# Small quadrant products regrouped between the large products of a Strassen-Winograd kernel

## What was changed

In an even pair TensorE's order around the small products was

    P1, p1 p5, P2, p2 p6, low-rank a_ps, P4, p7, low-rank c_ps, p3, P5, p4, low-rank b_ps, ...

and becomes

    P1, p1 p5 p2 p6, P2, low-rank a_ps, P4, low-rank c_ps, p7 p3 p4, P5, low-rank b_ps, ...

(P for the large products.) p6 and p4 go to the second half of d_ps, and not over the first. Three additions of 256 columns on VectorE become four, of 512, 256, 256 and 512 columns, and the orders of VectorE and ScalarE follow.

```diff
@@ tensor, even_pair
                 small_product(c_ps, 1, S1_, 0, t1_parts, True)
-                pe.wait_ge(m1_ready, p + 1)
-                product(2, p, 1)
-
-                pe.wait_ge(p2_copied, 2 * i - 1)
                 small_product(c_ps, 0, A12_, 1, w_parts[3][:, :, 2:4, 0:QUARTER], False)
                 pe.wait_ge(y_lo_ready, 6 * i - 5 + S2_)
                 pe.wait_ge(small_lo_ready, 3)
-                pe.wait_ge(p2_added, 3 * i - 2)
-                small_product(d_ps, 0, S2_, 0, t_parts[:, 1, :, :, :], False)
+                small_product(d_ps, 1, S2_, 0, t_parts[:, 1, :, :, :], False)
+
+                pe.wait_ge(m1_ready, p + 1)
+                product(2, p, 1)
 
                 pe.wait_ge(xa_lo_ready, 2 * p + 2)
                 pe.wait_ge(u2_ready, p + 1)
                 pe.wait_ge(b_sel_loaded[1], 64 * (p + 1))
                 low_rank(a_ps[0], 1, 0)
                 product(4, p, 1)
 
+                pe.wait_ge(p2_copied, 2 * i - 1)
+                pe.wait_ge(b_sel_loaded[0], 64 * (p + 1))
+                low_rank(c_ps, 0, 0).then_inc(lr11_done, 1)
+
                 pe.wait_ge(y_lo_ready, 6 * i - 5 + S4_)
                 small_product(c_ps, 1, S4_, 0, w_parts[3][:, :, 2:4, QUARTER:2 * QUARTER], False)
-                pe.wait_ge(b_sel_loaded[0], 64 * (p + 1))
-                low_rank(c_ps, 0, 0).then_inc(lr11_done, 1)
                 pe.wait_ge(y_lo_ready, 6 * i - 5 + S3_)
-                pe.wait_ge(p2_added, 3 * i - 1)
+                pe.wait_ge(p2_added, 4 * i - 1)
                 small_product(d_ps, 0, S3_, 0, t_parts[:, 0, :, :, :], False)
+                pe.wait_ge(y_lo_ready, 6 * i - 5 + A22_)
+                pe.wait_ge(small_lo_ready, 4)
+                small_product(d_ps, 1, A22_, 0, n_parts[:, :, :, :], False)
 
                 pe.wait_ge(m5_ready, p + 1)
                 product(5, p, 1)
-
-                pe.wait_ge(y_lo_ready, 6 * i - 5 + A22_)
-                pe.wait_ge(small_lo_ready, 4)
-                pe.wait_ge(p2_added, 3 * i)
-                small_product(d_ps, 0, A22_, 0, n_parts[:, :, :, :], False)
                 low_rank(b_ps, 0, 1).then_inc(lr12_done, 1)
@@ scalar, keep_p5, keep_p4 and even_pair
-                act.wait_ge(small_done, 7 * i - 4)
+                act.wait_ge(small_done, 7 * i - 3)
                 nc.scalar.copy(p2_b[:, QUARTER:HALF], c_ps[:, QUARTER:HALF]).then_inc(p2_copied, 1)
...
-                nc.scalar.copy(p2_b[:, 0:QUARTER], d_ps[:, 0:QUARTER]).then_inc(p2_copied, 1)
+                nc.scalar.copy(p2_b[:, 0:QUARTER], d_ps[:, QUARTER:HALF]).then_inc(p2_copied, 1)
...
                 take_u2(p, bank)
+                y_high(A22_, p, i)
                 x_high(2, p + 1, 0, i + 1)
-                y_high(A22_, p, i)
                 x_high(0, p + 1, 0, i + 1)
                 z_high(p, Z11, bank)
+                keep_p4(i)
                 z_high(p, Z22, bank)
                 x_high(1, p + 1, 0, i + 1)
-                keep_p4(i)
@@ vector, the additions (the old add_p2 goes) and even_pair
+            def add_p1_p6(i):
+                dve.wait_ge(small_done, 7 * i - 2)
+                dve.wait_ge(m1_ready, 2 * i + 1)
+                nc.vector.tensor_tensor(m1[:, :], d_ps[:, :], m1[:, :], ALU.add).then_inc(p2_added, 1)
+                dve.wait_ge(p2_added, 4 * i - 3)
+                nc.vector.tensor_tensor(m1[:, QUARTER:HALF], d_ps[:, 0:QUARTER], m1[:, QUARTER:HALF], ALU.add
+                                        ).then_inc(p2_added, 1)
+            def add_p6(i):
+                dve.wait_ge(p2_copied, 2 * i - 1)
+                nc.vector.tensor_tensor(p2_b[:, QUARTER:HALF], d_ps[:, QUARTER:HALF], p2_b[:, QUARTER:HALF], ALU.add
+                                        ).then_inc(p2_added, 1)
+            def add_p1_p7(i):
+                dve.wait_ge(p2_copied, 2 * i)
+                dve.wait_ge(p2_added, 4 * i - 1)
+                both = p2_b[:, :].rearrange("p (h o) -> p h o", h=2)
+                nc.vector.tensor_tensor(both, d_ps[:, None, 0:QUARTER].to_broadcast([P, 2, QUARTER]), both, ALU.add
+                                        ).then_inc(p2_added, 1)
...
+                y_low(S2_, i)
                 out_copy(p - 1, Z21)
-                y_low(S2_, i)
                 x_low(5, p, 1)
-                add_p2(i, 0)
+                add_p1_p6(i)
                 y_low(S4_, i)
                 y_low(S3_, i)
+                add_p6(i)
+                y_low(A22_, i)
                 x_low(2, p + 1, 0)
-                add_p2(i, 1)
-                y_low(A22_, i)
                 x_low(0, p + 1, 0)
                 z_sum(p, Z11, bank, i=i)
-                add_p2(i, 2)
                 z_sum(p, Z22, bank)
                 z_low(p, Z11, bank)
+                add_p1_p7(i)
                 z_low(p, Z22, bank)
```

More of the change, by code:

```diff
@@ L613, in odd_pair @@
                 pe.wait_ge(m1_ready, p + 1)
-                pe.wait_ge(p2_copied, 2 * i)
+                pe.wait_ge(p2_added, 4 * i)
                 product(2, p, 0)
@@ L958, in sum_m1 @@
                 dve.wait_ge(p2_copied, 2 * i)
-                dve.wait_ge(p2_added, 3 * i)
+                dve.wait_ge(p2_added, 4 * i)
                 nc.vector.tensor_tensor(m1[:, :], a_ps[1][:, :], p2_b[:, :], ALU.add).then_inc(m1_ready, 1)
@@ L966, in z_sum @@
                     if i is not None:
-                        dve.wait_ge(p2_added, 3 * i - 1)
+                        dve.wait_ge(small_done, 7 * i - 1)
+                        dve.wait_ge(p2_added, 4 * i - 2)
                 elif c == Z22:
```

## The computation

```python
w = weights[conditions]                      # one 128x128 matrix per batch
x = x + einsum('bct,bcd->bdt', x, w)         # layer 0
H = einsum('btd,od->bto', x, W)              # layer 1: 1024 x 1024, shared
xa = einsum('btd,brd->btr', x, A[adapter])   # rank 16, one adapter per batch
delta = einsum('btr,bor->bto', xa, B[adapter]) * scaling[adapter]
x = x + H + delta
```

## Where the time went without the edit

| what | before |
|---|---|
| median of 3 runs, us | 1539.41 (1539.2 to 1540.72) |
| profiled execution: its time / its span, us | 1540.92 / 1539.1 |
| granted clock of TensorE, mean | 0.997 |
| TensorE matmul busy, share of span | 1526.1 us, 99% |
| VectorE busy | 959.8 us, 62% |
| ScalarE busy | 690.2 us, 45% |
| GpSimd busy | 593.1 us, 39% |
| chain that ended last: TensorE / VectorE / DMA | 96% / 2% / 1% |

### Its profile

One profiled execution on the slowest core, in us unless ns is written; L12 is line 12 of the kernel. 1 busy time (PEld: TensorE's weight loads), 2 busy tenths in 40 slices (PEclk: granted clock), 3 DMA queues, 4 the chain that ended last, 5 costly groups with the idle time before them and its releaser, 6 DMA issues.

```text
span 1539.1 us, 31987 instructions
## 1 busy us (share of the span) xinstructions
PE 1526.1 (99%) x9049; PEld 1274.3 (83%) x9049; DVE 959.8 (62%) x1424; ACT 690.2 (45%) x1391; POOL 593.1 (39%) x587
## 2 busy tenths in 40 slices
PE   9899999999999999999999999999999999999998
PEld 7688888888888888888888888888888888888887
DVE  7966666566666566665666655666656666566654
ACT  5544444444444444444444444444444444444443
POOL 5534434333443244343333432444424434333440
PEclk9999999999999999999999999999999999999999
DMA  8454544544446445455454454444544544544452
GB/s 286 149 151 123 169 152 143 175 128 143 150 140 184 143 126 162 143 162 163 127 157 150 140 177 144 132 150 139 178 151 120 171 149 146 173 130 143 150 154 84
DMA packets 119361, 233.00 MB, mean 151 GB/s; under 512 B 17842, under 2 KB 50612, under 8 KB 119348
## 3 DMA queue, kind: packets, MB, share of 16 engines
q1 hardware_dynamic: 118772, 231.81, 49.1%
q10 hardware_dynamic: 576, 1.05, 0.2%
HBM read 164.10 MB, written 68.68 MB: 151 GB/s over the span
## 4 chain that ended last, share of the span: by engine, by line
PE 96%; DVE 2%; DMA 1%; issue 1%; ACT 0%; POOL 0%; SPq 0%; DVEq 0%; POOLq 0%
PE a_ps L368 44%; PE b_ps L368 22%; PE d_ps L379 6%; PE c_ps L379 4%; PE xa_ps L388 4%; PE out_ps L403 4%; PE out_ps L405 4%; PE out_ps L404 4%; PE a_ps L395 2%; PE c_ps L395 1%; PE b_ps L395 1%; DMA x_raw<-x_t_dram 1%; DVE z_parts L985 0%; DVE w_parts L904 0%; DMA arena<-w_t_dram 0%
## 5 line engine op out<-in xcount | busy, mean ns | idle before, releaser
L368 PE MATMUL a_ps<-w_parts,x_hi 128*128 128x512 f32 x2016 | 624.0, 391 | 0.7 <-DVE x_lo L931 0.7
L368 PEld LDWEIGHTS a_ps<-w_parts,x_hi 128*128 128x128 f32 x2016 | 377.5, 188 | 76.8 <-DVE x_lo L931 1.1
L368 PE MATMUL a_ps<-w_parts,x_lo 128*128 128x512 f32 x1008 | 393.5, 390 | 0.0
L368 PE MATMUL b_ps<-w_parts,x_hi 128*128 128x512 f32 x1008 | 315.7, 394 | 0.0
L931 DVE TENSOR_TENSOR x_lo<-x_sum,x_hi 128x512 fp32r<-128x512 f32 x252 | 180.9, 718 | 154.2 <-ACT x_hi L672 154.0
L1180 POOL TENSOR_TENSOR wc_raw<-wc_raw,ident 128x128 f32<-128x128 f32 x128 | 85.6, 689 | 429.1 <-DMA wc_raw<-cond_w_dram 429.1
L368 PEld LDWEIGHTS a_ps<-w_parts,x_lo 128*128 128x128 f32 x1008 | 189.7, 188 | 40.6
L368 PEld LDWEIGHTS b_ps<-w_parts,x_hi 128*128 128x128 f32 x1008 | 184.7, 188 | 41.8 <-issue 6.1
L931 DVE TENSOR_TENSOR x_lo<-x_raw,x_hi 128x512 fp32r<-128x512 f32 x127 | 120.9, 952 | 132.6 <-ACT x_hi L672 132.6
L672 ACT CAST x_hi<-x_sum 128x512 fp32r<-128x512 f32 x252 | 156.3, 621 | 103.7 <-PE a_ps L368 58.2
L368 PE MATMUL b_ps<-w_parts,x_lo 128*128 128x512 f32 x504 | 196.7, 390 | 0.0
(11 more groups left out here) (111 smaller groups left out, 2228.6 us busy)
## 6 DMA issues: line engine op xcount, KB each, us to landing
b_sel<-b_scratch SPq DMA_DIRECT2D x512, 128.0 KB, 2.7
x_raw<-x_t_dram SPq DMA_DIRECT2D x63, 1024.0 KB, 5.6
out_dram<-out_a SPq DMA_DIRECT2D x128, 256.0 KB, 2.1
out_dram<-out_b SPq DMA_DIRECT2D x128, 256.0 KB, 5.5
a_sel<-a_t_dram SPq DMA_DIRECT2D x128, 128.0 KB, 4.7
wc_raw<-cond_w_dram SPq DMA_DIRECT2D x128, 64.0 KB, 4.7
arena<-w_t_dram SPq DMA_DIRECT2D x2, 1024.0 KB, 8.8
arena<-w_t_dram ACTq DMA_DIRECT2D x4, 256.0 KB, 5.2
```

The costliest lines, as they stand in the source:

```text
L368: mm = nc.tensor.matmul(bank[:, :], lhs[home[s]][:, t], w_parts[s][:, v, k, :], start=OPENS[s] and k == 0 and v == 0 and lhs is x_hi, stop ...
```

## On the chip

The kernel now needs 2.1% more time.

| what | before | after |
|---|---|---|
| median of 5 runs, us | 1539.41 (1539.11 to 1540.9) | 1571.87 (1571.43 to 1573.57) |
| ratio to before, 95% interval | | 1.021 (1.0198 to 1.0223) |
| profiled execution: time / span, us | 1540.92 / 1539.1 | 1573.57 / 1571.7 |
| granted clock of TensorE, mean | 0.997 | 0.998 |
| TensorE matmul busy | 1526.1, 99% | 1532.8, 98% |

The kernel is slower by 32.5 us, which is 1.05 us for each of the 31 even pairs. The range given ended at 1571, so it missed the time by 0.9 us.

What follows compares the result with a forecast made beforehand. It took TensorE, busy for 99% of the span, to bound the kernel. 1539.4 before, plus 28.2 for the new stall in 31 even pairs, less 1.5 given back, made 1566 us, range 1560 to 1571.

Steps and rivals of the forecast that it cites:

- TensorE bounds the kernel, so that a new wait goes straight into the time: Whole kernel: TensorE is busy for 99% of the span, so a wait added to it goes straight into the time.
- between 400 and 1000 us no instruction of TensorE waited for another engine: Trace of the kernel before, 400 to 1000 us: no TensorE instruction waited for another engine, given as support for the bound.
- the wait for the copy becomes exposed in each even pair: Even pairs, low-rank product into a_ps: with p2 and p6 ahead of product 2, nothing is left to hide the copy.
- the stall is 1.14 - 0.23 = 0.91 us: Each even pair: 1.14 us seen in an odd pair, less the normal step of 0.23; 31 x 0.91 = 28.2 us.
- 1 to 2 us come back: Two of four passages from small products into a product go: 0.03 to 0.06 us per pair, 1 to 2 in all.
- VectorE's longer additions and the earlier operands cost nothing: VectorE: about 1 us more per even pair, but 62% busy; p6's operands come over a microsecond early; no other stall.

## Review

### Why the prediction was right in its mechanism and 6 us short

The measured outcome is 1571.87 us against 1539.41, ratio 1.021 (1.0198 to 1.0223). Its main cause: in each of the 31 even pairs (every second turn of the loop) the low-rank product into the PSUM bank a_ps has to wait until ScalarE has copied that bank to u2. The change moved the twelve small matmuls that covered this copy ahead of product 2. TensorE now stands still for 1.13 us per pair, 34.9 us in all, of which some 2 us come back. With these twelve matmuls put back behind product 2, with their waits, and all else of the change kept, the kernel took 1537.08 us, 1.9 us less than the one before it (1539.0 beside it).

- **That TensorE bounds the kernel, so that a new wait goes straight into the time: right.** With six of the small matmuls put back, 0.71 us a pair, 21.2 of an expected 22 us came back. And 217 added matmuls, 26 us of work, cost nothing as long as they ran in the stall (1570.54 us). The prediction also said that between 400 and 1000 us no instruction of TensorE waited for another engine. That held for matmuls; weight loads did wait there for the copy to u2, 12 times by about 0.2 us, all in odd pairs.
- **That the wait for the copy becomes exposed in each even pair: right.** The waits after show it 31 times, each at most 0.9 us by the matmul's start; before, no matmul waited for it.
- **That the stall is 1.14 - 0.23 = 0.91 us: the step that failed.** It measured 1.13 us. The 1.14 us was taken from an odd pair, where the same copy releases the same product. Two things were missed.
  - The smaller: it ended at the low-rank matmul's recorded start, but the next matmul followed 0.27 us behind it and not 0.23; measured to that next matmul, the odd pair gives 1.41 - 0.455 = 0.95 us. Four other matmuls filled the gap there, and five undisturbed steps of 0.227 us are 1.14 us too, so this span is TensorE's own pace; only the weight load and the next matmul show what the copy held up. That the span came so near to what the copy needs was luck.
  - The larger: by the semaphore numbers in the traces the wait for u2 stands in the odd pair on the weight load of the low-rank matmul, in the even pair on a semaphore instruction (line 580, 51 ns), with a register instruction (line 581, 36 ns) between it and the load. In the pair shown both start behind the copy's end, at 712.10 and 712.21 against 712.06. From the copy's end to the weight load it took 0.05 us there and 0.24 us here. With the two other waits, long fulfilled, moved ahead of product 2, the load came after 0.06 us, the stall was 1.40 - 0.455 = 0.95 us, and the kernel took 1566.87 us, 5.0 us less. With only one of them moved it was 0.12 us and 1569.02 us. So these 5 us are shown by runs and by the trace.
- **That 1 to 2 us come back: about right in size, its reason only in part.** With the stall covered, the rest of the change brought 1.9 us (ratio 0.9988, 0.9979 to 0.9998); from the stall and the whole loss one gets 34.9 - 32.5 = 2.4 us. The reason given was that two of four passages from small to large products go. The largest part that the trace shows lies in product 5, which stands behind small products in both kernels: from its first matmul to its successor it took 2.74 us (717.76 to 720.50) and not 2.79 (702.30 to 705.09). Whether it is the fewer passages or the two waits for VectorE's additions (p2_added) that went has not been tried apart.
- **That VectorE's longer additions and the earlier operands cost nothing: right.** The kernel of 1537.08 us had all of the additions. And in the trace after no matmul and no weight load of a small product waits for another engine.

The sum with the measured terms: 1539.4 + 34.9 - 2.4 = 1571.9 us; the last term is the difference itself, so only 34.9 is measured by itself. The range was too narrow above: it left 5 us over 1566 for a term multiplied by 31, of which an error of 0.2 us already makes 6 us.

Side by side, the load came 0.24 us after the copy's end with two instructions ahead of it, 0.12 us with one, and 0.05 us with none. Why one such instruction, listed with 36 or 51 ns, goes with a load that comes 0.07 to 0.12 us later is not shown by any run. One rival was that the stall would shrink if TensorE was kept running up to the release. No such gain was seen: with filler matmuls running and the wait on one register instruction the load came 0.12 us after the copy's end, and with TensorE idle and the wait placed alike also 0.12 us.

### What to carry to other kernels

Work between the last matmul into a PSUM bank and the next one into it wasn't neutral filler here, though it had nothing to do with that bank: it covered the copy out of it, 0.59 us of ScalarE, and without it TensorE stood still for 1.13 us. Before moving such work, look for what waits for a copy behind it, and price the gap: here it was 1.40 to 1.58 us from the last matmul before the copy to the second one after it, less the normal steps. If a stall must stay, let the matmul itself carry the wait on which it ends, and put waits that are long fulfilled ahead of the work before; here that alone was worth 5.0 of 32.5 us. When a duration is taken over from another place of the same trace, see that the waits stand the same way there, and that it isn't simply the time of the work in between.

### What was unexpected of the hardware

- What stood between the wait and the matmul in TensorE's own program was paid after the release. With a semaphore and a register instruction ahead of the matmul, its weight load came 0.23 to 0.26 us after the end of ScalarE's copy; with one register instruction it was 0.12 to 0.13 us, and with the wait on the matmul's weight load 0.05 to 0.06 us. Each was seen in all even pairs of a trace and went with the time of the kernel: 1571.87, 1569.02 and 1566.87 us.
- Whether TensorE was running or idle when the copy ended made no difference to that step (0.12 us both times), and a stall of about 1 us every 48 us left the granted clock where it was (0.998 against 0.997).
